# Moving the second layer norm's last step ahead of the last up-projection group on VectorE

## The chip, the cores and the metric

The kernel runs on all 8 cores of one Trainium2 chip. Each core takes 2 of the 16 sequences of 4,096 tokens and runs the same program on them; no core needs anything of another. The metric is the device time of the slowest core, in microseconds (us), lower being better.

## The reference

One layer on x of shape (16, 4096, 1024): a state-space mixer, a residual with layer norm, a quantized feed-forward block, and a second residual with layer norm. Cut to what matters:

```python
def fixed_quant(x, width, frac_width):
    scale = jnp.float32(2.0 ** frac_width)
    imax = jnp.float32(2 ** (width - 1) - 1)
    imin = jnp.float32(-2 ** (width - 1))
    return jnp.clip(jnp.round(x * scale), imin, imax) / scale

def ssm(x):                                   # d_model 1024, state 128
    u, gate = split(x @ W_in.T)
    b_t = u @ W_state.T
    dt_t = minimum(softplus(u @ W_dt.T + b_dt), 10)
    decay = exp(-dt_t * (softplus(A_log) + 1e-4))
    h = scan(h = decay * h + (1 - decay) * b_t)
    return ((h @ W_C.T) * silu(gate) + x * D) @ W_out.T

def ffn(x):                                   # 1024 -> 4096 -> 1024
    h = fixed_quant(x, 8, 4) @ fixed_quant(w1, 8, 6).T + fixed_quant(b1, 8, 6)
    h = relu(fixed_quant(h, 8, 4))
    return fixed_quant(h, 8, 4) @ fixed_quant(w2, 8, 6).T + fixed_quant(b2, 8, 6)

x = layernorm(x + ssm(x))
x = layernorm(x + ffn(x))
```

## The kernel before

Everything is kept transposed: features on the 128 partitions, tokens along the free dimension. A core has 8,192 tokens. Stage A (the first 840 us or so) runs the mixer over 16 tiles of 512 tokens and stores x + ssm(x) as bf16 in DRAM (`r1s`). Then the feed-forward weights are loaded and quantized. Stage B, which holds the change, runs over 32 tiles of 256 tokens.

Stage B is a software pipeline over `it` from -1 to 32 (line 563). In one round three tiles are in work:

- tile `t1 = it + 1`: first layer norm. TensorE sums the tile and its squares with a vector of ones (lines 576 to 580), VectorE makes mean and variance rows (`rows_and_s`: L515, L520, L525), ScalarE the inverse deviation (L531, L534), TensorE spreads both rows over 128 partitions into two PSUM banks (`emit_bcasts`), and VectorE subtracts and multiplies (`emit_apply`: L552 and L558, 8 instructions each, here on `x_sb`). Then it is quantized into `xq_sb` (L646, L651, L657, twice 4 each).
- tile `t2 = it`: up-projection, 32 groups of 8 matmuls (`w1q`, `xq_sb`), in 8 sub-groups (`gsub` 0 to 7) of 4 groups. Each group fills one PSUM bank, and VectorE takes a sub-group with 4 instructions of L706, 4 of L713 and 4 of L721, which writes `hq_sb`. There is one `hq_sb`, and the down-projection of the next round waits for the last of its writes (`hq_vd`, line 592).
- tile `t3 = it - 1`: down-projection, 8 groups of 32 matmuls (`w2q`, `hq_sb`), each taken by one VectorE instruction (L594, with the residual) and one ScalarE square (L601). Then the sums and rows of the second layer norm follow, the spreading of its rows (`emit_ln2_rows`), and its last step, `emit_ln2_apply`: 8 of L552 and 8 of L558 that write `ob`, and one transfer of `ob` to `outT`.

Each engine runs its own list of instructions strictly in the order in which the program emits them; `wait` puts a semaphore wait in front of the next one. In one round TensorE's list is: sums for t1, down-projection of t3 (with the spreading for t1 after the fourth group), sums for t3, up-projection of t2, with the spreading of t3's rows after sub-group 6.

PSUM has 8 banks, handed out in turn by `take_bank` (line 185): a bank's next user waits for the last VectorE or ScalarE instruction that read it. A full round takes 48 banks (2 for the sums of t1, 8 + 2 in the down-projection, 2 for the sums of t3, 32 + 2 in the up-projection), so the turns are the same each time. Counting back 8 from the first bank of the down-projection: 2 for the sums of the next t1, 4 for sub-group 7, and 2 for the spread rows of t3. So the first group of the down-projection takes the bank that held the spread mean (`bmb2`), which `emit_apply` frees after its eighth L552, and the second group the bank of the spread inverse deviation (`brs2`), freed after the eighth L558.

Of the kernel before, what the change touches and what calls it, by code (L numbers as in the profile page):

```python
# [34 lines left out]
def build_nc(debug=False):  # L35
# [110 lines left out]
    with contextlib.ExitStack() as st:  # L146
# [14 lines left out]
        def wait(eng, sem, val, force=False, selfdep=False):  # L161
            if val is None or val <= 0:
                return
            if not force and not selfdep and own_sem.get(eng) == sem:
                return
            if not force and waited[eng].get(sem, 0) >= val:
                return
            waited[eng][sem] = max(waited[eng].get(sem, 0), val)
            emit(eng, lambda E, s=sems[sem], v=val: E.wait_ge(s, v))  # L169
# [4 lines left out]
        def op(eng, fn, inc=None, inck=1):  # L174
            if inc is None:
                emit(eng, fn)
                return None
            cnt[inc] += inck
            emit(eng, lambda E, f=fn, s=sems[inc], k=inck: f(E).then_inc(s, k))
            return cnt[inc]  # L180
# [13 lines left out]
        def free_bank(b, sem, val):  # L194
            bank_owner[b] = (sem, val)

        def mm_group(lhs_rhs, out_ap, pre_waits=()):
            b = take_bank()
            for s_name, v in pre_waits:
                wait("T", s_name, v)  # L200
            n = len(lhs_rhs)
            for i, (lhs, rhs) in enumerate(lhs_rhs):
                kw = dict(start=(i == 0), stop=(i == n - 1))
                if i == n - 1:
                    tv = op("T", lambda E, l=lhs, r=rhs, o=out_ap(b), kw=kw:
                            E.matmul(o, l, r, **kw), inc="tm")  # L206
                else:
                    op("T", lambda E, l=lhs, r=rhs, o=out_ap(b), kw=kw:
                       E.matmul(o, l, r, **kw))  # L209
            return b, tv  # L210
# [4 lines left out]
        def ln_slice(b, T):  # L215
            return pb[b][:, 0:T]
# [4 lines left out]
        def dma(eng, q, out_ap, in_ap, pre=()):  # L221
            for s_name, v in pre:
                wait(eng, s_name, v)
            return op(eng, lambda E, o=out_ap, i=in_ap: E.dma_start(out=o, in_=i),
                      inc=q, inck=16)
# [312 lines left out]
        def emit_bcasts(rows, rows_vd, sv):  # L538
            mr, tr, vr, rr = rows
            bmb, tv_mb = mm_group([(ones_row[:], mr[0:1, :])],  # L540
                                  lambda b: ln_slice(b, TB),
                                  pre_waits=[("vd", rows_vd)])
            brs, tv_rs = mm_group([(ones_row[:], rr[0:1, :])],
                                  lambda b: ln_slice(b, TB),
                                  pre_waits=[("sd", sv)])
            return bmb, brs, tv_rs

        def emit_apply(src_chunks, dst_chunks, bmb, brs, tv_rs):
            wait("V", "tm", tv_rs)
            for c in range(DC):  # L550
                vv1 = op("V", lambda E, c=c, b=bmb, s=src_chunks[c], d=dst_chunks[c]:
                         E.tensor_tensor(out=d, in0=s, in1=ln_slice(b, TB),  # L552
                                         op=ALU.subtract), inc="vd")
            free_bank(bmb, "vd", vv1)
            wait("V", "vd", vv1, selfdep=True)
            for c in range(DC):
                vv2 = op("V", lambda E, c=c, b=brs, d=dst_chunks[c]:
                         E.tensor_tensor(out=d, in0=d, in1=ln_slice(b, TB),  # L558
                                         op=ALU.mult), inc="vd")
            free_bank(brs, "vd", vv2)  # L560
            return vv2

        for it in range(-1, NTB + 1):
# [3 lines left out]
            do3 = 0 <= t3 < NTB  # L567
# [100 lines left out]
            def emit_ln2_rows():  # L668
                rows2_vd, sv2 = ln2_rows[0]
                return emit_bcasts(rows2, rows2_vd, sv2)  # L670

            def emit_ln2_apply(bcasts):
                bmb2, brs2, tvrs2 = bcasts
                if t3 >= 1 and out_store[t3 - 1] is not None:
                    wait("V", "qo", out_store[t3 - 1])
                src2 = [r2_sb[:, c, :] for c in range(DC)]
                dst2 = [ob[:, c, :] for c in range(DC)]
                apply2_vd = emit_apply(src2, dst2, bmb2, brs2, tvrs2)
                if debug and t3 == 0:
                    dma("Y", "qd", dbg["hq0"].rearrange("(c p) t -> p c t", p=128),  # L680
                        hq_sb[:, :, :], pre=[("vd", st3["hq_vd"])])
                colp = slice(t3 * TB, (t3 + 1) * TB)
                dstap = outT.rearrange("(c p) t -> p c t", p=128)[:, :, colp]
                out_store[t3] = dma("Y", "qo", dstap, ob[:, :, :],
                                    pre=[("vd", apply2_vd)])
# [3 lines left out]
            if do2:  # L689
                p2 = t2 % 2  # L690
                hq_vd = None
                for gsub in range(HC // 4):
                    groups = []
                    for j in range(4):
                        hc = gsub * 4 + j
                        mlist = [(w1q[:, k, hc * 128:(hc + 1) * 128],
                                  xq_sb[:, p2, k, :]) for k in range(DC)]
                        groups.append(mm_group(mlist, lambda bb: ln_slice(bb, TB),
                                               pre_waits=[("vd", state[t2]["xq_vd"])]))
                    wait("V", "vd", prev_htmp_v[0], selfdep=True)  # L700
                    wait("V", "sd", prev_htmp_s[0])
                    for j in range(4):
                        b, tv = groups[j]
                        hc = gsub * 4 + j
                        wait("V", "tm", tv)
                        v = op("V", lambda E, b=b, hc=hc, j=j: E.tensor_scalar(  # L706
                            out=htmp8b[:, j, :], in0=ln_slice(b, TB),
                            scalar1=b1q16[:, hc:hc + 1], scalar2=16.0,
                            op0=ALU.add, op1=ALU.mult), inc="vd")
                        free_bank(b, "vd", v)  # L710
                    wait("V", "vd", v, selfdep=True)
                    for j in range(4):
                        v = op("V", lambda E, j=j: E.tensor_scalar(  # L713
                            out=htmp8b[:, j, :], in0=htmp8b[:, j, :],
                            scalar1=MAGIC, scalar2=MAGIC,
                            op0=ALU.add, op1=ALU.subtract), inc="vd")
                    prev_htmp_v[0] = v
                    wait("V", "vd", v, selfdep=True)
                    for j in range(4):
                        hc = gsub * 4 + j  # L720
                        v = op("V", lambda E, j=j, hc=hc: E.tensor_scalar(  # L721
                            out=hq_sb[:, hc, :], in0=htmp8b[:, j, :],
                            scalar1=127.0, scalar2=0.0,
                            op0=ALU.min, op1=ALU.max), inc="vd")
                    hq_sd = None
                    prev_htmp_v[0] = v
                    if gsub == 6 and do3:
                        ln2_bcasts = emit_ln2_rows()
                state[t2]["hq_vd"] = v
                if do3:  # L730
                    emit_ln2_apply(ln2_bcasts)
            if 0 <= it + 2 < NTB and "sq1_sd" not in state[it + 2]:
                emit_sq1(it + 2)

# [42 lines left out]
def _get_nc():  # L777
    if "nc" not in _NC_CACHE:
        _NC_CACHE["nc"] = build_nc()
    return _NC_CACHE["nc"]  # L780
# [39 lines left out]
```

How the kernel before makes its waits and increments, by code:

```python
        def wait(eng, sem, val, force=False, selfdep=False):  # L161
            if val is None or val <= 0:
                return
            if not force and not selfdep and own_sem.get(eng) == sem:
                return
            if not force and waited[eng].get(sem, 0) >= val:
                return
            waited[eng][sem] = max(waited[eng].get(sem, 0), val)
            emit(eng, lambda E, s=sems[sem], v=val: E.wait_ge(s, v))
# [4 lines left out]
        def op(eng, fn, inc=None, inck=1):  # L174
            if inc is None:
                emit(eng, fn)
                return None
            cnt[inc] += inck
            emit(eng, lambda E, f=fn, s=sems[inc], k=inck: f(E).then_inc(s, k))
            return cnt[inc]
```

## Time and profile before

| what | us |
|---|---|
| median of 2 runs | 3577.29 |
| the two runs | 3529.95 and 3624.64 |
| the profiled execution | 3522.64 |
| its span on the slowest core (core 5) | 3521.1 |
| spans of all 8 cores | 3510.2 to 3521.1 |

The profiled execution is another one than the two timed runs. Its span is the time from the first to the last instruction of the slowest core, and 1.54 us lie around it. PE is TensorE, DVE VectorE, ACT ScalarE, SP the SyncE queue that issues the transfers of stage B. All timelines below are core 5's.

### The profile page before, as it was taken

What the parts mean: (1) busy time and instruction counts of PE and PEld (TensorE: products, weight loads), DVE (VectorE), ACT (ScalarE), POOL (GpSimd) and SP (SyncE); (2) the same over time, 40 slices, a digit from 0 to 9 for tenths busy, and PEclk for the clock granted to TensorE, in tenths of its full rate; (3) what the DMA queues carried; (4) which work ended last, traced back from release to release, by engine and by line L of the source; (5) the groups of instructions that cost most, each with busy time, mean ns of one, the idle gap of its engine ahead of it and who ended that gap; (6) DMA issues with size and microseconds to landing.
All of it is one profiled execution on the core that took longest, in us unless ns stands there. A gap on an engine that the chain in (4) does not pass through costs nothing.

```text
span 3521.1 us, 55365 instructions; the slowest of 8 cores (3510.2 to 3521.1 us)
## 1 busy us (share of the span) xinstructions
PE 2893.1 (82%) x21120; PEld 2099.4 (60%) x21120; DVE 2017.8 (57%) x5836; ACT 466.7 (13%) x979; POOL 19.0 (1%) x26
## 2 busy tenths in 40 slices
PE   2999999994058888888888888888888888888888
PEld 1444444441036776677667776776677766766776
DVE  0344433444876556666665566666655566666655
ACT  1322223320011100010001010100011001000100
POOL 0000000000000000000000000000000000000000
PEclk9999999997569999999999999999999999999999
DMA  8133223324710000000000000000000000000000
GB/s 117 25 48 48 41 39 42 48 36 119 250 60 19 19 19 19 25 19 19 19 25 25 19 19 25 19 19 19 19 31 19 19 25 19 19 19 19 25 13 25
DMA packets 109811, 128.10 MB, mean 36 GB/s; under 512 B 3936, under 2 KB 102240, under 8 KB 108528
## 3 DMA queue, kind: packets, MB, share of 16 engines
q1 hardware_dynamic: 71936, 83.89, 7.5%
q0 software_dynamic: 20976, 23.89, 5.8%
q10 hardware_dynamic: 16640, 16.78, 2.2%
q8 instruction: 173, 2.83, 0.3%
q14 instruction: 86, 0.70, 0.1%
HBM read 98.07 MB, written 50.33 MB: 42 GB/s over the span
## 4 chain that ended last, share of the span: by engine, by line
PE 67%; DVE 24%; issue 3%; DMA 2%; another core or an unknown queue 2%; DVEq 1%; ACT 0%; ACTq 0%; SPq 0%
PE pb L209 60%; PE pb L206 8%; DVE htmp8b L706 4%; DVE htmp8b L713 3%; DVE hq_sb L721 3%; DVE x_sb L552 2%; DVE x_sb L558 2%; DVE ob L552 2%; DVE htmp8b L651 2%; DVE htmp8b L646 2%; DVE xq_sb L657 2%; DMA wstage_a<-w1T 1%; DMA wstage_a<-w2T 1%; DVEq L169 1%
## 5 line engine op out<-in xcount | busy, mean ns | idle before, releaser
L209 PE MATMUL pb<-hq_sb,w2q 128*128 128x256 bf16 x7936 | 964.7, 284 | 187.9 <-DVE ob L552 173.3
L209 PE MATMUL pb<-xq_sb,w1q 128*128 128x256 bf16 x7168 | 950.9, 281 | 176.9 <-DVE x_sb L558 54.3
L209 PEld LDWEIGHTS pb<-hq_sb,w2q 128*128 128x128 bf16 x7936 | 803.9, 102 | 329.5 <-issue 206.3
L209 PEld LDWEIGHTS pb<-xq_sb,w1q 128*128 128x128 bf16 x7168 | 707.2, 101 | 325.2 <-issue 228.0
L594 DVE SCALAR_TENSOR_TENSOR r_sb<-pb,b2q,x_sb 128x256 bf16<-128x256 f32 x256 | 123.9, 484 | 765.8 <-PE pb L206 765.8
L209 PE MATMUL pb<-xb,winT_sb 128*128 128x512 bf16 x1792 | 430.2, 380 | 62.1 <-DMA xb<-xT 62.1
L706 DVE TENSOR_SCALAR htmp8b<-pb,b1q 128x256 f32<-128x256 f32 x1024 | 424.9, 476 | 42.4 <-DVE hq_sb L721 35.1
L209 PEld LDWEIGHTS pb<-xb,winT_sb 128*128 128x128 bf16 x1792 | 175.0, 98 | 275.3 <-issue 68.6
L206 PE MATMUL pb<-xq_sb,w1q 128*128 128x256 bf16 x1024 | 287.2, 280 | 0.0
L721 DVE TENSOR_SCALAR hq_sb<-htmp8b 128x256 bf16<-128x256 f32 x1024 | 230.6, 289 | 28.2 <-DVE htmp8b L713 0.9
L713 DVE TENSOR_SCALAR htmp8b<-htmp8b 128x256 f32<-128x256 f32 x1024 | 230.7, 289 | 27.8 <-DVE htmp8b L706 0.5
L388 DVE TENSOR_TENSOR r_sb<-pb,xb 128x512 bf16<-128x512 f32 x128 | 88.5, 692 | 244.0 <-PE pb L206 244.0
L209 PE MATMUL pb<-z_sb,woutT_sb 128*128 128x512 bf16 x896 | 216.7, 382 | 9.5 <-DVE z_sb L420 9.5
L531 ACT ACTIVATE row<-row,cb_eps 1x256 f32<-1x256 f32 x64 | 32.5, 507 | 1427.0 <-DVE row L525 1414.0
L601 ACT ACTIVATE sqb<-r_sb 128x256 bf16<-128x256 bf16 x256 | 106.6, 416 | 839.0 <-DVE r_sb L594 839.0
L209 PEld LDWEIGHTS pb<-z_sb,woutT_sb 128*128 128x128 bf16 x896 | 88.1, 98 | 117.2 <-issue 13.0
L209 PE MATMUL pb<-r1ld,ones_bf 128*1 128x256 bf16 x224 | 31.1, 281 | 152.9 <-DMA r1ld<-r1s 152.7
L333 DVE TENSOR_SCALAR ld_t<-sp_t,negrate 128x512 f32<-128x512 f32 x16 | 7.8, 486 | 203.9 <-ACT sp_t L329 203.9
L312 ACT CAST u_bf<-pb 128x512 bf16<-128x512 f32 x128 | 74.9, 585 | 373.4 <-PE pb L206 373.4
L209 PEld LDWEIGHTS pb<-r1ld,ones_bf 128*1 128x1 bf16 x224 | 16.6, 85 | 165.0 <-issue 160.3
L206 PEld LDWEIGHTS pb<-xq_sb,w1q 128*128 128x128 bf16 x1024 | 103.2, 101 | 14.5
L507 ACT ACTIVATE sqb<-r1ld 128x256 bf16<-128x256 bf16 x256 | 81.4, 399 | 193.4 <-DMA r1ld<-r1s 193.4
(91 smaller groups left out, 1838.6 us busy)
## 6 DMA issues: line engine op xcount, KB each, us to landing
outT<-ob SPq DMA_DIRECT2D x32, 1024.0 KB, 4.5
xb<-xT POOLq DMA_DIRECT2D x16, 1024.0 KB, 17.6
r1s<-r_sb ACTq DMA_DIRECT2D x16, 1024.0 KB, 9.2
r1ld<-r1s SPq DMA_DIRECT2D x32, 512.0 KB, 4.2
wstage_a<-w1T SPq DMA_DIRECT2D x4, 2048.0 KB, 10.1
wstage_b<-w1T SPq DMA_DIRECT2D x4, 2048.0 KB, 10.9
wstage_a<-w2T SPq DMA_DIRECT2D x4, 2048.0 KB, 9.3
wstage_b<-w2T SPq DMA_DIRECT2D x4, 2048.0 KB, 8.7
```

The lines of the kernel that those rows point to most:

```text
L206: E.matmul(o, l, r, **kw), inc="tm")
L209: E.matmul(o, l, r, **kw))
L312: sv = op("S", lambda E, b=b, e=e, p=par: E.copy(out=u_bf[:, p, e, :], in_=full(b)), inc="sd")
L388: vv = op("V", lambda E, b=b, e=e, p=parp, xp=tp % 3: E.tensor_tensor(out=r1_sb[:, p, e, :], in0=full(b), in1=xb[:, xp, e, :], op=ALU.add) ...
L507: sqv = op("S", lambda E, c=c, p=p: E.activation(out=sqb1[:, c, :], in_=r1ld[:, p, c, :], func=AF.Square), inc="sd")
L552: E.tensor_tensor(out=d, in0=s, in1=ln_slice(b, TB), op=ALU.subtract), inc="vd")
L558: E.tensor_tensor(out=d, in0=d, in1=ln_slice(b, TB), op=ALU.mult), inc="vd")
L594: r2_vd = op("V", lambda E, b=b, e=e, p=p3: E.scalar_tensor_tensor(out=r2_sb[:, e, :], in0=ln_slice(b, TB), scalar=b2q[:, e:e + 1], in1=x1 ...
L601: sq2_sds.append(op("S", lambda E, e=e: E.activation(out=sqb2[:, e, :], in_=r2_sb[:, e, :], func=AF.Square), inc="sd"))
L706: v = op("V", lambda E, b=b, hc=hc, j=j: E.tensor_scalar(out=htmp8b[:, j, :], in0=ln_slice(b, TB), scalar1=b1q16[:, hc:hc + 1], scalar2=16 ...
L713: v = op("V", lambda E, j=j: E.tensor_scalar(out=htmp8b[:, j, :], in0=htmp8b[:, j, :], scalar1=MAGIC, scalar2=MAGIC, op0=ALU.add, op1=ALU. ...
L721: v = op("V", lambda E, j=j, hc=hc: E.tensor_scalar(out=hq_sb[:, hc, :], in0=htmp8b[:, j, :], scalar1=127.0, scalar2=0.0, op0=ALU.min, op1 ...
```

## The change

Before, `emit_ln2_rows` was called after sub-group 6 and `emit_ln2_apply` after sub-group 7, at the end of the up-projection. Now both are called after sub-group 6. So the 16 VectorE instructions of the second layer norm's last step, and the transfer of `ob`, are emitted ahead of the 12 VectorE instructions of sub-group 7. Rounds 1 to 31 are changed (31 of them); in round 32 there is no up-projection, and the call at line 688 is as before.

```diff
                     if gsub == 6 and do3:
-                        ln2_bcasts = emit_ln2_rows()
+                        emit_ln2_apply(emit_ln2_rows())
                 state[t2]["hq_vd"] = v
-                if do3:
-                    emit_ln2_apply(ln2_bcasts)
```

VectorE's list at the end of round 2, before (every later round is alike, and round 1 but for the wait on `qo`). The rows begin with the last part of sub-group 6 (`L721` is the write of `hq_sb`); `vd`, `tm` and `qo` are the semaphores of VectorE, TensorE and the output transfers.

```order
L721 TENSOR_SCALAR hq_sb<-htmp8b 128x256 [waits vd]
L721 TENSOR_SCALAR hq_sb<-htmp8b 128x256 x3
L706 TENSOR_SCALAR htmp8b<-pb,b1q_47 128x256 [waits vd,tm]
L706 TENSOR_SCALAR htmp8b<-pb,b1q_47 128x256 [waits tm] x3
L713 TENSOR_SCALAR htmp8b<-htmp8b 128x256 [waits vd]
L713 TENSOR_SCALAR htmp8b<-htmp8b 128x256 x3
L721 TENSOR_SCALAR hq_sb<-htmp8b 128x256 [waits vd]
L721 TENSOR_SCALAR hq_sb<-htmp8b 128x256 x3
L552 TENSOR_TENSOR ob<-r_sb,pb 128x256 [waits qo]
L552 TENSOR_TENSOR ob<-r_sb,pb 128x256 x7
L558 TENSOR_TENSOR ob<-ob,pb 128x256 [waits vd]
L558 TENSOR_TENSOR ob<-ob,pb 128x256 x7
```

The same place now, from the same row of sub-group 6:

```order
L721 TENSOR_SCALAR hq_sb<-htmp8b 128x256 [waits vd]
L721 TENSOR_SCALAR hq_sb<-htmp8b 128x256 x3
L552 TENSOR_TENSOR ob<-r_sb,pb 128x256 [waits qo,tm]
L552 TENSOR_TENSOR ob<-r_sb,pb 128x256 x7
L558 TENSOR_TENSOR ob<-ob,pb 128x256 [waits vd]
L558 TENSOR_TENSOR ob<-ob,pb 128x256 x7
L706 TENSOR_SCALAR htmp8b<-pb,b1q_47 128x256 [waits tm] x4
L713 TENSOR_SCALAR htmp8b<-htmp8b 128x256 [waits vd]
L713 TENSOR_SCALAR htmp8b<-htmp8b 128x256 x3
L721 TENSOR_SCALAR hq_sb<-htmp8b 128x256 [waits vd]
L721 TENSOR_SCALAR hq_sb<-htmp8b 128x256 x3
L515 TENSOR_SCALAR row_0_53<-pb 1x256 [waits tm]
```

The block of L552 and L558 on `ob` stood behind sub-group 7 and now stands ahead of it; its first instruction has a wait on TensorE (`tm`) of its own, and the first L706 of sub-group 7 has lost its wait on VectorE's earlier writes. What followed (L515, the rows for t1) now follows sub-group 7 directly.

TensorE's list at the start of the down-projection of round 2, before: the sums of the squares for t1, then the first two groups and the start of the third.

```order
L209 MATMUL pb<-sqb_85,ones_bf 1x256 [waits vd,sd]
L209 MATMUL pb<-sqb_85,ones_bf 1x256 x6
L206 MATMUL pb<-sqb_85,ones_bf 1x256
L209 MATMUL pb<-hq_sb,w2q 128x256 [waits vd]
L209 MATMUL pb<-hq_sb,w2q 128x256 x30
L206 MATMUL pb<-hq_sb,w2q 128x256
L209 MATMUL pb<-hq_sb,w2q 128x256 [waits vd]
L209 MATMUL pb<-hq_sb,w2q 128x256 x30
L206 MATMUL pb<-hq_sb,w2q 128x256
```

The same place now:

```order
L209 MATMUL pb<-sqb_85,ones_bf 1x256 [waits vd,sd]
L209 MATMUL pb<-sqb_85,ones_bf 1x256 x6
L206 MATMUL pb<-sqb_85,ones_bf 1x256
L209 MATMUL pb<-hq_sb,w2q 128x256 [waits vd]
L209 MATMUL pb<-hq_sb,w2q 128x256 x30
L206 MATMUL pb<-hq_sb,w2q 128x256
L209 MATMUL pb<-hq_sb,w2q 128x256 x31
L206 MATMUL pb<-hq_sb,w2q 128x256
```

TensorE's matmuls keep their order. The first group of the down-projection waits on VectorE in both; the wait in front of the second group (for the eighth L558) is gone, as the first group's wait now covers it.

## Rows read from the trace of the kernel before

**Rows 1.** The page: span, busy times, and the chain that ended last.

```profile
span 3521.1 us, 55365 instructions; the slowest of 8 cores (3510.2 to 3521.1 us)
...
PE 2893.1 (82%) x21120; PEld 2099.4 (60%) x21120; DVE 2017.8 (57%) x5836; ACT 466.7 (13%) x979; POOL 19.0 (1%) x26
...
PE 67%; DVE 24%; issue 3%; DMA 2%; another core or an unknown queue 2%; DVEq 1%; ACT 0%; ACTq 0%; SPq 0%
```

**Rows 2.** Waits: engine, line <- waited for: us in total, times, longest us.

```profile
DVE r_sb L594 <- PE pb L206: 765.8, 255, 4.8
...
PE pb L209 <- DVE ob L552: 173.3, 29, 6.3
...
PE pb L209 <- DVE hq_sb L721: 14.6, 3, 5.2
```

**Rows 3.** Timeline, end of one up-projection: start us, us, engine, line, [idle before <-releaser].

```profile
2070.78 0.93 PE L209 MATMUL pb<-r1ld,ones_bf 128*1 128x256 bf16 x7
...
2071.10 0.90 DVE L721 TENSOR_SCALAR hq_sb<-htmp8b 128x256 bf16<-128x256 f32 x4
...
2072.18 1.66 DVE L706 TENSOR_SCALAR htmp8b<-pb,b1q 128x256 f32<-128x256 f32 x4 [0.18 <-DVE hq_sb L721]
...
2072.41 0.27 PE L206 MATMUL pb<-sqb,ones_bf 128*1 128x256 bf16 x1
2073.95 0.90 DVE L713 TENSOR_SCALAR htmp8b<-htmp8b 128x256 f32<-128x256 f32 x4
2074.95 0.90 DVE L721 TENSOR_SCALAR hq_sb<-htmp8b 128x256 bf16<-128x256 f32 x4
2075.77 2.73 DVE L552 TENSOR_TENSOR ob<-r_sb,pb 128x256 f32<-128x256 bf16 x8
2078.60 2.74 DVE L558 TENSOR_TENSOR ob<-ob,pb 128x256 f32<-128x256 f32 x8
...
2078.64 5.69 PE L209 MATMUL pb<-hq_sb,w2q 128*128 128x256 bf16 x31 [5.96 <-DVE ob L552]
2081.26 0.41 DVE L515 TENSOR_SCALAR row<-pb 1x256 f32<-1x256 f32 x1
```

**Rows 4.** TensorE's timeline, down-projections that waited for hq_sb, rounds 1, 31, 32.

```profile
1057.88 5.77 PE L209 MATMUL pb<-hq_sb,w2q 128*128 128x256 bf16 x31 [5.20 <-DVE hq_sb L721]
...
3410.56 5.33 PE L209 MATMUL pb<-hq_sb,w2q 128*128 128x256 bf16 x31 [5.13 <-DVE hq_sb L721]
...
3475.98 5.06 PE L209 MATMUL pb<-hq_sb,w2q 128*128 128x256 bf16 x31 [4.26 <-DVE hq_sb L721]
```

**Rows 5.** Line L706 alone: durations (ns min/median/max), and what it waited for.

```profile
L706 DVE TENSOR_SCALAR htmp8b<-pb,b1q x1024: 462/475/485, 1027.1 to 3473.3; 128x256 f32<-128x256 f32 x171
...
  DVE hq_sb L721: 35.1, 197
  PE pb L206: 7.1, 31
```

**Rows 6.** VectorE's timeline: the longest waits in front of L706.

```profile
2150.95 1.66 DVE L706 TENSOR_SCALAR htmp8b<-pb,b1q 128x256 f32<-128x256 f32 x4 [0.53 <-DVE hq_sb L721]
...
2928.23 1.66 DVE L706 TENSOR_SCALAR htmp8b<-pb,b1q 128x256 f32<-128x256 f32 x4 [0.53 <-PE pb L206]
```

**Rows 7.** Stretches: length, busy PE, PEld, DVE, ACT, POOL, PEclk, DMA share, GB/s.

```profile
2076.00:2076.80 0.80, 0.00 (x0) 0.00 (x0) 0.80 (x4) 0.00 (x0) 0.00 (x0) 0.65 0.00 0
...
2082.40:2083.20 0.80, 0.80 (x7) 0.55 (x5) 0.31 (x1) 0.40 (x1) 0.00 (x0) 0.58 1.01 345
...
2084.20:2110.00 25.80, 25.80 (x232) 22.48 (x230) 3.39 (x7) 2.92 (x7) 0.00 (x0) 1.00 0.05 17
```

**Rows 8.** TensorE's timeline after its longest wait in stage B's first rounds.

```profile
1012.89 2.27 PE L206 MATMUL pb<-row,ones_row 1*128 1x256 f32 x4 [9.73 <-DVE row L525]
...
1018.30 0.93 PE L209 MATMUL pb<-xq_sb,w1q 128*128 128x256 bf16 x7
```

**Rows 9.** The page: the output transfer, KB each, us to landing.

```profile
outT<-ob SPq DMA_DIRECT2D x32, 1024.0 KB, 4.5
```

## The prediction

> **What bounds the kernel now.** I read the page first, then the waits, then the timeline of one round, then the clock by stretches. The page gives a span of 3521.1 us with TensorE busy 82% and a chain that ended last of 67% TensorE and 24% VectorE [rows 1]: two engines share the path, and the question is which of them holds it where the change is made. The waits say it in two places. In the down-projection VectorE waits for TensorE: 255 times in front of L594, 765.8 us in all [rows 2]; from 2084.2 to 2110.0 TensorE is busy for all of the 25.80 us [rows 7]. At the start of the down-projection TensorE waits for VectorE: 29 times for `ob` L552, 173.3 us in all, and 3 times for `hq_sb` L721, 14.6 us [rows 2]. In the up-projection before it VectorE is behind TensorE and never rests: in front of its 1,024 L706 it waited 35.1 us for its own L721 before (197 pieces of some 0.18) and only 7.1 us for TensorE [rows 5].
>
> The timeline shows the end of a round [rows 3]. TensorE ends its last matmul, the sums for t1, at 2072.41 + 0.27 = 2072.68. VectorE only starts sub-group 7 at 2072.18. It writes the last `hq_sb` at 2074.95 + 0.90 = 2075.85, and goes on with the eight L552 on `ob` (to 2078.50). The first down-projection matmul starts at 2078.64, after 5.96 us of idle. Its weights and data were complete at 2075.85; what held it was its PSUM bank, which is the one with the spread mean that L552 reads. A round is thus one chain, first VectorE's work, then TensorE's 8 groups. From round 1 to round 31 the starts of the down-projection are (3410.56 - 1057.88) / 30 = 78.4 us apart [rows 4].
>
> **What the change removes.** The bank is free before sub-group 7 is even taken, so the wait for `ob` goes. What is late next is `hq_sb`. Had nothing else moved, TensorE would start 0.15 us after its last write, as it did in round 31, where no sums for t1 stand between and the bank is another one: there the wait was for L721 [rows 4]. That is 2075.85 + 0.15 = 2076.00, and 2078.64 - 2076.00 = 2.64 us would be won in each of 29 rounds. I take the 0.15 from the difference of 2078.64 and L552's end, 0.14, and round up.
>
> **What the change adds.** VectorE's list now holds 16 more instructions ahead of sub-group 7, and the last write of `hq_sb` stands behind them. Their price, from starts: from the first L552 to what follows the last L558, 2081.26 - 2075.77 = 5.49 us [rows 3]. Two joints change. The L552 follows an L721 at 0.82 us from that block's start (2075.77 - 2074.95), where the L706 followed at 1.08 (2072.18 - 2071.10), because L706 overwrites `htmp8b` and waits for its last reader; behind L558 that wait is long over. So the last write of `hq_sb` comes later by 0.82 + 5.49 - 1.08 = 5.23 us: in the round shown at 2075.85 + 5.23 = 2081.08, and TensorE starts at 2081.23 instead of 2078.64.
>
> Net, per round with the bank wait: 5.23 - 2.64 = 2.59 us later; 29 rounds (the count in [rows 2]) make 75.1 us. The down-projections of rounds 31 and 32 never waited for `ob`, but for `hq_sb` [rows 4], since those rounds have no sums for t1 and the banks fall otherwise; they only pay: 2 x 5.23 = 10.5 us. The down-projection of round 1 follows a round without a second layer norm (5.20 us of idle, unchanged [rows 4]). Sum: 75.1 + 10.5 = 85.6 us.
>
> **Is it hidden or given back?** VectorE has no hole ahead of sub-group 7: the gap is the 0.18 us counted above, and the two longest in front of any L706 read late in the rounds are 0.53 us [rows 3, 6]. Behind the start of the down-projection nothing gives it back: TensorE is busy without a break there [rows 7], and VectorE, which waits 3 us in front of each L594, is not late for anything in it. The rows for t1 (L515 and on) follow sub-group 7 at 2081.0 instead of 2081.26, and are wanted by TensorE only after its fourth group. Everything up to the next round's end shifts by the same 2.59 us.
>
> The other edits I cost at nothing. The L552's new wait on TensorE is for two spreading products that TensorE issues ahead of sub-group 7, and in the round shown it had finished even sub-group 7 and started the sums for t1 by 2070.78 [rows 3]; if every such wait cost what the L706's does, 0.18 us, it would be 31 x 0.18 = 5.6 us. The wait that disappears from the second group costs nothing before: the eighth L558 ends at 2081.34, and that group starts after 2084. SyncE's transfer of `ob` starts some 4 us earlier and takes 4.5 us [rows 9], then beside sub-group 7 instead of beside the first group of the down-projection; the 1,024 L706 ran in 462 to 485 ns whatever stood beside them [rows 5], which bounds the 12 instructions at 12 x 0.023 = 0.3 us a round.
>
> **The clock.** The pause of TensorE grows from 5.96 to 8.55 us. The granted clock leaves 1.00 between 2076.0 and 2076.8, more than 3 us after the last matmul, and returns between 2082.4 and 2083.2, about 4.3 us into the new work [rows 7]; at 1.2 GHz for that long the first group took 5.69 us, while a group at 2.4 GHz starts every 3.5. The fall is inside the pause already, so a longer pause has no second fall to give. Whether the return comes later after a longer pause is unknown; the nearest row is the pause of 9.73 us before 1012.89, after which the full rate is back at 1018.30 [rows 8], 5.4 us on instead of 4.3. Half of that 1.1 us is lost: 0 to 0.55 us for 31 rounds, 0 to 17 us. The other end is below nothing: the pause of 5.13 us was followed by 5.33 us, one of 5.20 by 5.77 [rows 4], so the groups scatter by some 0.4 us; averaged over 31 rounds I allow 3 us of gain. I take 0, as 29 like rounds say more than one of other work.
>
> The profiled execution then takes 3522.64 + 85.6 = 3608.2 us; from the faster of the two timed runs, 3529.95, it would be 3615.6. I predict 3611. The median shown, 3577.29, lies between runs of 3529.95 and 3624.64, so a timed run of the same program can stand 2.7% above another; against such a median the new time is +1%, against like runs +2.4%.
>
> **The rivals.**
>
> *The bank wait was the whole loss (faster).* If the 16 instructions found room on VectorE ahead of sub-group 7, only the gain would remain: 29 x 2.64 = 76.6 us, 3522.64 - 76.6 = 3446 us. For it: the 173.3 us in the waits' row of `ob`, which look recoverable. Its point of decision is the idle time of VectorE ahead of sub-group 7; it turns to a gain when this exceeds 2.59 us a round. Against it: 0.18 us in the round shown, 0.53 at most. The Trainium skill (Perfetto Trace Analysis, section Optimizing Tensor Performance, on matmuls) says that independent groups should rotate through the banks so that emptying one overlaps the next group's matmuls; by that rule an earlier release is a gain. The trace agrees that the bank was what came last [rows 2, 3], but not that its release was the only thing outstanding: the data came 2.65 us ahead of it, and now comes after it. Chance 0.03.
>
> *The shift is smaller than it looks (within 2%).* If the joints cost less or part of the shift is taken up, for example 0.5 us a round by a shorter stretch at 1.2 GHz or by TensorE's waits in the next up-projection, 85.6 falls to about 70 us: 3593. Nothing in the rows supports a take-up, but 2%, about what a measurement of this kernel can tell from no change, is 70.5 us and near. It is also what comes out if the timed runs lie unequally. Chance 0.18.
>
> *The longer pause costs clock as well (slower by more).* 0.55 us x 31 = 17 us on top: 3625. Chance 0.12, against one row of other work and 29 of this.
>
> *My forecast:* 3611, with a range of its own of 3600 to 3620 for the one execution. Chance 0.67.
>
> **How the numbers follow.** Slower by over 2%: the forecast and the clock's rival, 0.67 + 0.12 = 0.79; within 2%: 0.18; faster: 0.03. The low end takes in the smaller shift, with a few us below it: 3585. The high end has to hold the clock's 17 us and the spread that the two timed runs show: 3624.64 + 85.6 would be 3710, and half-way between the like runs' 3616 and that is 3663; I put it at 3690. Left out are the gain and the extreme of the spread.
>
> **What would show it.** Right: in the waits TensorE's row for `ob` L552 is gone, and one for `hq_sb` L721 with about 32 entries and 29 x 8.55 + 2 x 9.9 + 5.2 = 273 us stands in its place; the timeline has L552, L558, then L706, L713, L721 without a gap; starts of the down-projection are 81.0 us apart; TensorE's busy time is as before. Wrong in size: the first groups take 6.2 us and not 5.7. Wrong altogether: VectorE waits for TensorE in front of sub-group 7, or the pauses do not grow.

## The result and the profile after

The changed kernel is slower: 1.0263 times the kernel before, with a 95% interval of 1.0247 to 1.0279. Its median is 3618.86 us over 11 runs (3612.68 to 3753.94), that of the kernel before over its 10 runs 3563.87 (3516.71 to 3674.23); both kernels have executions in which the cores of a die run at a lower clock, and these are left out of all ratios here. Profiled against profiled it is 3615.04 against 3522.64, 92.4 us more, and 3613.5 against 3521.1 in the span. I had predicted 3611 us, from a sum of 85.6 us.

The page of the changed kernel, the lines that answer to [rows 1]:

```profile
span 3613.5 us, 55292 instructions; the slowest of 8 cores (3600.4 to 3613.5 us)
...
PE 2883.6 (80%) x21051; PEld 2084.7 (58%) x21120; DVE 2015.3 (56%) x5836; ACT 467.0 (13%) x979; POOL 19.0 (1%) x26
...
PE 54%; DVE 36%; issue 5%; DMA 2%; another core or an unknown queue 2%; DVEq 1%; ACT 0%; ACTq 0%; SPq 0%
```

VectorE does the same 5,836 instructions in the same time, and TensorE the same matmuls (69 of their records are missing), so its busy time tells little. What has moved is the chain: VectorE's share of it rises from 24% to 36%. A reader who looks at busy time alone sees nothing here. The waits, which answer to [rows 2]:

```profile
DVE r_sb L594 <- PE pb L206: 869.7, 256, 6.4
...
PE pb L209 <- DVE hq_sb L721: 273.1, 32, 10.4
```

The row of `ob` L552, 173.3 us, is gone, as the change intends. In its place `hq_sb` L721 has grown from 14.6 to 273.1 us. VectorE, for its part, waits 104 us more for TensorE in front of L594: before, its eight L558 (2.74 us a round) ran beside the first group of the down-projection, and now they are done ahead of it, so VectorE stands idle there.

The timeline of the end of one round, which answers to [rows 3]:

```profile
2102.66 0.90 DVE L721 TENSOR_SCALAR hq_sb<-htmp8b 128x256 bf16<-128x256 f32 x4
...
2103.48 2.73 DVE L552 TENSOR_TENSOR ob<-r_sb,pb 128x256 f32<-128x256 bf16 x8
2103.97 0.27 PE L206 MATMUL pb<-sqb,ones_bf 128*1 128x256 bf16 x1
2106.32 2.74 DVE L558 TENSOR_TENSOR ob<-ob,pb 128x256 f32<-128x256 f32 x8
2108.97 1.65 DVE L706 TENSOR_SCALAR htmp8b<-pb,b1q 128x256 f32<-128x256 f32 x4
2110.74 0.90 DVE L713 TENSOR_SCALAR htmp8b<-htmp8b 128x256 f32<-128x256 f32 x4
2111.74 0.90 DVE L721 TENSOR_SCALAR hq_sb<-htmp8b 128x256 bf16<-128x256 f32 x4
2112.56 0.41 DVE L515 TENSOR_SCALAR row<-pb 1x256 f32<-1x256 f32 x1
2112.79 6.46 PE L209 MATMUL pb<-hq_sb,w2q 128*128 128x256 bf16 x31 [8.54 <-DVE hq_sb L721]
```

The joints are the ones of the sum: L552 0.82 us after the L721 before it starts, L706 5.49 us after L552, the last `hq_sb` at 2112.64, TensorE 0.15 us later. TensorE had finished its sums at 2104.24. The pause is 8.54 us (8.52 in most rounds) where 8.55 was forecast.

What the sum does not have is in the first group behind the pause. Its matmuls took 5.69 us in [rows 3], and 6.46 here. Over the changed kernel they scatter:

```profile
2112.79 6.46 PE L209 MATMUL pb<-hq_sb,w2q 128*128 128x256 bf16 x31 [8.54 <-DVE hq_sb L721]
2194.55 4.87 PE L209 MATMUL pb<-hq_sb,w2q 128*128 128x256 bf16 x31 [8.52 <-DVE hq_sb L721]
2275.27 5.46 PE L209 MATMUL pb<-hq_sb,w2q 128*128 128x256 bf16 x31 [8.87 <-DVE hq_sb L721]
...
3496.76 5.69 PE L209 MATMUL pb<-hq_sb,w2q 128*128 128x256 bf16 x31 [10.36 <-DVE hq_sb L721]
...
3567.79 6.02 PE L209 MATMUL pb<-hq_sb,w2q 128*128 128x256 bf16 x31 [9.51 <-DVE hq_sb L721]
```

From 4.81 to 6.47 us, 5.95 on the mean of all 32 first groups on this core; before it was 5.06 to 5.78, mean 5.63. In the busy time of all down-projection matmuls this is 974.8 us against 964.7, first the changed kernel, then the one before (line, operation, out<-in, count | busy us, mean ns | idle before us and what ended it):

```profile
L209 PE MATMUL pb<-hq_sb,w2q 128*128 128x256 bf16 x7936 | 974.8, 286 | 273.1 <-DVE hq_sb L721 273.1
```

```profile
L209 PE MATMUL pb<-hq_sb,w2q 128*128 128x256 bf16 x7936 | 964.7, 284 | 187.9 <-DVE ob L552 173.3
```

The clock by stretches says why; columns as in [rows 7], the changed kernel at the group of 4.87 us:

```profile
2189.60:2190.40 0.80, 0.00 (x0) 0.00 (x0) 0.80 (x3) 0.00 (x0) 0.00 (x0) 1.00 0.00 0
2190.40:2191.20 0.80, 0.00 (x0) 0.00 (x0) 0.80 (x4) 0.00 (x0) 0.00 (x0) 0.55 0.00 0
...
2196.80:2197.60 0.80, 0.80 (x7) 0.59 (x5) 0.00 (x0) 0.05 (x1) 0.00 (x0) 0.68 0.00 0
```

and at the group of 6.46 us:

```profile
2108.00:2108.80 0.80, 0.00 (x0) 0.00 (x0) 0.80 (x4) 0.00 (x0) 0.00 (x0) 0.85 0.00 0
...
2116.80:2117.60 0.80, 0.80 (x5) 0.58 (x4) 0.00 (x0) 0.00 (x0) 0.00 (x0) 0.50 0.00 0
...
2118.40:2119.20 0.80, 0.80 (x8) 0.62 (x7) 0.00 (x0) 0.00 (x0) 0.00 (x0) 0.75 0.00 0
```

In the first, the clock is back some 2.8 us into the new work, which begins at 2194.55. In the second the work begins at 2112.79; 4 us into it the clock is still at 0.50, its level of 1.2 GHz, and it is back only after some 6 us, between 2118.4 and 2119.2. It falls inside the pause both times, so the longer pause has no second fall; what differs is when it returns. The starts of the down-projections of rounds 1 and 31 are (3496.76 - 1055.43) / 30 = 81.38 us apart on the mean, against 78.42.

### The profile page after: what moved, and what is told of

It is laid out like the page before. It is cut to its first block, busy times and chain, and to the rows that moved or that the text cites. A ratio compares the mean times of both kernels' runs of the same rounds, so it can differ in the third digit from the quotient of the medians.

```text
span 3613.5 us, 55292 instructions; the slowest of 8 cores (3600.4 to 3613.5 us)
## 1 busy us (share of the span) xinstructions
PE 2883.6 (80%) x21051; PEld 2084.7 (58%) x21120; DVE 2015.3 (56%) x5836; ACT 467.0 (13%) x979; POOL 19.0 (1%) x26
## 3 DMA queue, kind: packets, MB, share of 16 engines
q8 instruction: 173, 2.83, 0.3%
## 4 chain that ended last, share of the span: by engine, by line
PE 54%; DVE 36%; issue 5%; DMA 2%; another core or an unknown queue 2%; DVEq 1%; ACT 0%; ACTq 0%; SPq 0%
PE pb L209 48%; DVE htmp8b L706 8%; PE pb L206 6%; DVE htmp8b L713 5%; DVE hq_sb L721 5%; DVE x_sb L552 2%; DVE x_sb L558 2%; DVE ob L552 2%; DVE ob L558 2%; DVE htmp8b L651 2%; DVE htmp8b L646 2%; DVE xq_sb L657 2%; DMA wstage_a<-w1T 1%; DMA wstage_a<-w2T 1%
## 5 line engine op out<-in xcount | busy, mean ns | idle before, releaser
L209 PE MATMUL pb<-hq_sb,w2q 128*128 128x256 bf16 x7936 | 974.8, 286 | 273.1 <-DVE hq_sb L721 273.1
L209 PE MATMUL pb<-xq_sb,w1q 128*128 128x256 bf16 x7168 | 927.6, 276 | 187.0 <-DVE x_sb L558 54.3
L209 PEld LDWEIGHTS pb<-xq_sb,w1q 128*128 128x128 bf16 x7168 | 690.5, 99 | 338.7 <-issue 253.9
L594 DVE SCALAR_TENSOR_TENSOR r_sb<-pb,b2q,x_sb 128x256 bf16<-128x256 f32 x256 | 123.9, 484 | 869.7 <-PE pb L206 869.7
L706 DVE TENSOR_SCALAR htmp8b<-pb,b1q 128x256 f32<-128x256 f32 x1024 | 424.8, 476 | 36.5 <-DVE hq_sb L721 33.1
L206 PE MATMUL pb<-xq_sb,w1q 128*128 128x256 bf16 x1024 | 282.1, 276 | 0.0
L721 DVE TENSOR_SCALAR hq_sb<-htmp8b 128x256 bf16<-128x256 f32 x1024 | 230.7, 289 | 28.1 <-DVE htmp8b L713 0.9
L206 PEld LDWEIGHTS pb<-xq_sb,w1q 128*128 128x128 bf16 x1024 | 101.4, 99 | 12.8
```

Source lines behind the costliest of these rows:

```text
L594: r2_vd = op("V", lambda E, b=b, e=e, p=p3: E.scalar_tensor_tensor(out=r2_sb[:, e, :], in0=ln_slice(b, TB), scalar=b2q[:, e:e + 1], in1=x1 ...
L706: v = op("V", lambda E, b=b, hc=hc, j=j: E.tensor_scalar(out=htmp8b[:, j, :], in0=ln_slice(b, TB), scalar1=b1q16[:, hc:hc + 1], scalar2=16 ...
L721: v = op("V", lambda E, j=j, hc=hc: E.tensor_scalar(out=hq_sb[:, hc, :], in0=htmp8b[:, j, :], scalar1=127.0, scalar2=0.0, op0=ALU.min, op1 ...
```

## The experiments

Each kernel ran beside the kernel before on one chip, and each ratio is against it.

### Half of the step moved

VectorE's 8 subtractions stand ahead of sub-group 7, the 8 multiplications behind it (`emit_ln2_sub` and `emit_ln2_mul` are the two halves of `emit_ln2_apply`; the edit is shown against the kernel before). This frees the first bank early and puts only half of the work ahead of `hq_sb`.

```diff
                     if gsub == 6 and do3:
-                        ln2_bcasts = emit_ln2_rows()
+                        ln2_subbed = emit_ln2_sub(emit_ln2_rows())
                 state[t2]["hq_vd"] = v
                 if do3:
-                    emit_ln2_apply(ln2_bcasts)
+                    emit_ln2_mul(*ln2_subbed)
```

> The 8 subtractions (L552) of the second layer norm's last step stand ahead of sub-group 7, the 8 multiplications (L558) behind it. My theory (one chain, VectorE's list up to the last write of hq_sb, then TensorE): hq_sb comes later by 0.82 + 2.83 - 1.08 = 2.57 us, the bank wait of 2.64 us goes, so 29 x (-0.07) + 2 x 2.57 = +3 us against the kernel before; pause of TensorE 5.9 us, first group of the down-projection about 5.6 us. Rival (any wait for the bank removed is a gain): faster by up to 76 us. Rival (taking VectorE away from sub-group 7 costs as in the changed kernel, whatever the bank): about half of its +93, that is +46 us.

It ran twice, the second time for an interval:

> The kernel with the subtractions ahead of sub-group 7 and the multiplications behind it once more, for an interval. My sum says +3 us; its first look had first groups of the down-projection 0.25 us longer than before's, 31 of them 8 us, so I now expect +3 to +11 us, a ratio of 1.001 to 1.003. The rivals stand as they did: -76, or +46.

Neither set gave one: three executions in all can be counted, 3530.2, 3531.6 and 3523.95 us, against 3517.4 to 3528.6 for the kernel before in the same two sets. So it stands within some 10 us of the kernel before. That is too coarse to test the +3 of the sum, but both rivals, -76 and +46 us, are out. The timeline (L556 is here the subtraction, L716 the first and L731 the last step of a sub-group, L565 the multiplication):

```profile
2073.96 0.90 DVE L731 TENSOR_SCALAR hq_sb<-htmp8b 128x256 bf16<-128x256 f32 x4
2074.77 2.73 DVE L556 TENSOR_TENSOR ob<-r_sb,pb 128x256 f32<-128x256 bf16 x8
...
2077.42 1.65 DVE L716 TENSOR_SCALAR htmp8b<-pb,b1q 128x256 f32<-128x256 f32 x4
...
2080.19 0.90 DVE L731 TENSOR_SCALAR hq_sb<-htmp8b 128x256 bf16<-128x256 f32 x4
2081.00 2.73 DVE L565 TENSOR_TENSOR ob<-ob,pb 128x256 f32<-128x256 f32 x8
...
2081.24 5.96 PE L209 MATMUL pb<-hq_sb,w2q 128*128 128x256 bf16 x31 [5.70 <-DVE hq_sb L731]
```

TensorE now waits for `hq_sb`, and starts only 0.26 us less late than it did for the bank (5.70 us of pause against 5.96): the same number of VectorE instructions stands ahead of it, 12 + 8, in the other order. The 8 subtractions cost 2.65 us here, with an L716 behind them, and not 2.83 as with the multiplications behind them; the first group takes 5.96 us and not 5.69, which gives the gain back.

### The bank wait taken away in the old order

`bank_rr` is the counter by which `take_bank` hands out the banks; here it is moved on by two ahead of the down-projection.

```diff
                 sq2_sds = []
+                if do1 and t3 >= 1:
+                    bank_rr[0] += 2
                 for e in range(DC):
```

> The order of before; the down-projection skips two banks in rounds 2 to 30, so that its first group takes a bank of sub-group 7 and not the one with the spread mean. My theory: TensorE waits for hq_sb only and starts 0.15 us after its last write, 2.64 us earlier in 29 rounds: -76.6 us against before (about 3444 for a run at 3520), pause 3.3 us instead of 5.96. If a shorter pause also keeps part of the clock, as the pauses of 4.26 and 5.13 us with first groups of 5.06 and 5.33 us hint, up to 1 us more a round: -105. Rival (the chain has another wait right behind the bank's): 0 to -20 us.

Measured: 0.974 (0.9719 to 0.9761), -92 us on 3524; it took 3430.7 and 3431.9 us. The wait for `ob` is gone, and VectorE does its 16 instructions beside the running down-projection (L723 is the last write of `hq_sb`):

```profile
2112.25 0.90 DVE L723 TENSOR_SCALAR hq_sb<-htmp8b 128x256 bf16<-128x256 f32 x4
2113.07 2.73 DVE L552 TENSOR_TENSOR ob<-r_sb,pb 128x256 f32<-128x256 bf16 x8
...
2113.30 5.21 PE L209 MATMUL pb<-hq_sb,w2q 128*128 128x256 bf16 x31 [3.64 <-DVE hq_sb L723]
```

So the bank wait was real. The pauses are 2.65 us shorter, which is the sum's -76.6 us, and the other 15 us are the clock's: the first groups of rounds 2 to 30 take 5.17 us on the mean and not 5.66, some 0.5 us less. The changed kernel went for this gain and paid for it twice over.

### The same banks skipped in the changed kernel

The edit above in the changed kernel.

> The changed kernel with the same two banks skipped. My theory: the bank was free long before hq_sb in the changed kernel, so nothing changes against it: +93 us against before, pause 8.52 us. Rival (the changed kernel still loses to the banks): it comes down towards before.

Measured: 1.0252 (1.0226 to 1.0277), the changed kernel's ratio within the intervals; TensorE waits for `hq_sb` 32 times and 272.6 us in all (core 1), against 273.1. In the changed kernel the banks hold nothing up.

### The step two sub-groups early

```diff
-                    if gsub == 6 and do3:
+                    if gsub == 5 and do3:
```

> The second layer norm's last step stands ahead of sub-group 6 and not only of sub-group 7. My theory: VectorE's list ahead of the last hq_sb is equally long, and VectorE has no gap in it, so this equals the changed kernel: +93 us against before, within 10. Rival (the cost comes from what stands next to sub-group 7, or from a place where VectorE waits for TensorE): another time than the changed kernel, by 30 us or more.

Measured: 1.0242 (1.022 to 1.0264), again the changed kernel's time. What moves is where TensorE stands still:

```profile
2095.43 2.73 DVE L552 TENSOR_TENSOR ob<-r_sb,pb 128x256 f32<-128x256 bf16 x8
2098.27 2.80 DVE L558 TENSOR_TENSOR ob<-ob,pb 128x256 f32<-128x256 f32 x8
2098.31 0.93 PE L209 MATMUL pb<-xq_sb,w1q 128*128 128x256 bf16 x7 [2.18 <-DVE ob L552]
...
2101.21 1.65 PE L209 MATMUL pb<-xq_sb,w1q 128*128 128x256 bf16 x7 [1.87 <-DVE ob L558]
...
2108.63 5.21 PE L209 MATMUL pb<-hq_sb,w2q 128*128 128x256 bf16 x31 [2.15 <-DVE hq_sb L721]
```

One pause of 8.5 us has become three shorter ones: by the waits 2.1 and 1.8 us on the mean in front of two up-projection groups that now wait for the spread rows' banks, and 3.1 us in front of the down-projection. The starts of the rounds stay 81.0 us apart on the mean, although the clock falls in other places (in the round shown it is already down in the up-projection, where the seven matmuls at 2101.21 take 1.65 us and not 0.93). The chain runs through VectorE there, so TensorE's pauses are only where its slack shows.

### The clock taken out of the changed kernel

TensorE gets 56 matmuls to do in the pause. They write to the first bank of the down-projection, which the group behind them starts anew.

```diff
-        def mm_group(lhs_rhs, out_ap, pre_waits=()):
+        def mm_group(lhs_rhs, out_ap, pre_waits=(), fill=0):
             b = take_bank()
+            for _ in range(fill):
+                op("T", lambda E, b=b: E.matmul(ln_slice(b, TB), w2q[:, 0, 0:128],
+                                                w1q[:, 0, 0:TB], start=True, stop=True))
...
-                                     pre_waits=[("vd", st3["hq_vd"])])
+                                     pre_waits=[("vd", st3["hq_vd"])],
+                                     fill=56 if e == 0 and do1 and t3 >= 1 else 0)
```

> The changed kernel with 56 added matmuls (w2q by w1q, 128x256, each overwritten by the group that follows) in the first bank of the down-projection, between the sums for t1 and the wait for hq_sb, in rounds 2 to 30. They start when the eighth L552 frees the bank, about 2.1 us after the last sum, and fill the pause until just before hq_sb is written. My theory (the 8.52 us pause itself is VectorE's, the 7 us over my sum are TensorE's clock): the clock stays at 1.00, the first group takes 3.5 us instead of 5.96 on average, so -2.4 x 29 = -70 us against the changed kernel, +23 against before; the starts of the down-projection are 81.4 - 2.4 = 79.0 us apart. Rival (the first group is slow for another reason, its operands or the transfer of ob beside it): no change, or slower by the added matmuls.

Measured: 1.0105 (1.0085 to 1.0125), +37 us against before and so 56 less than the changed kernel, where I had expected 70 less. Most rounds go as expected (L200 is the added matmuls, L725 the last write of `hq_sb`, L212 the group behind):

```profile
2090.20 6.27 PE L200 MATMUL pb<-w1q,w2q 128*128 128x256 bf16 x56 [2.10 <-DVE ob L555]
...
2095.57 0.90 DVE L725 TENSOR_SCALAR hq_sb<-htmp8b 128x256 bf16<-128x256 f32 x4
2096.39 0.41 DVE L518 TENSOR_SCALAR row<-pb 1x256 f32<-1x256 f32 x1
2096.62 3.54 PE L212 MATMUL pb<-hq_sb,w2q 128*128 128x256 bf16 x31
```

The group takes 3.54 us and starts 0.15 us after the last `hq_sb`; 78.8 us lie between the rounds' starts. In 6 of the 29 rounds the added matmuls take 7.94 us and not 6.27; five of these six end intervals of 80.1 to 80.5 us, and the first, in round 2, stands behind the unchanged round 1. That first one in the timeline, and then the clock (columns as in [rows 7]):

```profile
1139.40 7.94 PE L200 MATMUL pb<-w1q,w2q 128*128 128x256 bf16 x56 [2.08 <-DVE ob L555]
```

```profile
1140.40:1143.20 2.80, 2.80 (x15) 1.91 (x13) 2.80 (x10) 0.00 (x0) 0.00 (x0) 0.50 0.05 14
...
1144.40:1147.00 2.60, 2.60 (x26) 2.32 (x25) 2.28 (x9) 0.00 (x0) 0.00 (x0) 1.00 0.69 230
```

After the 2.1 us in which the bank is not free yet, the clock falls to 0.50 about 1 us into the added matmuls, and they end only after `hq_sb` is written. So the clock was taken out in most rounds, not in all, and six such rounds are some 9 us of the 14 that are missing. The rest lies outside the change: in the profiled execution the first down-projection starts at 1065.51 us, where the changed kernel's starts at 1055.43. What stands ahead of it is the same in both kernels and differs from core to core (1051.6 to 1065.5 us over the 8 cores here). From the first start to the last, the rounds took 2448.5 us against 2512.4, 63.9 less.

### The clock taken out of the kernel with skipped banks

The two edits together in the old order, with 26 added matmuls.

> The kernel with the skipped banks (the order of before) and 26 such matmuls in its shorter pause. My theory: first group 3.5 us instead of 5.2, so -1.65 x 29 = -48 us against the skipped banks alone, about -140 against before. With the clock taken out of both, the difference between this kernel and the changed kernel with 56 added matmuls is the pure shift of VectorE's list: 5.23 us a round for 31 rounds, 162 us. Rival (the order on VectorE has another price, in its instructions beside a busy TensorE): the difference departs from 162 by over 15 us.

Measured: 0.9601 (0.9582 to 0.9621), -141 us against before as expected. Against the changed kernel with added matmuls this is 1.0105 - 0.9601 = 5.04% of about 3525, 178 us, one us beyond the 15 that I had allowed around 162. In rounds in which neither has a fall of the clock, the starts are 78.8 and 73.6 us apart: 5.2 us, the 5.23 of the sum. The traces account for the other 16. From the first start of a down-projection to the last, the two kernels took 2448.5 and 2278.7 us, 169.7 apart, which is the 162 and the 6 rounds above (some 9 us). The remaining 9.5 us lie ahead of the first down-projection (1065.51 against 1056.04 us on the two profiled cores), where the programs are the same. The rival, another price of the order on VectorE, finds nothing in these rounds.

### A version that beats both

With the chain known (VectorE from the last L594 to the last `hq_sb`, then TensorE's down-projection), work can be moved out of VectorE's part to where VectorE does have idle time, between the L594. The first layer norm's last step and the quantization go in halves (`emit_ln1_half`, whose body is left out here, does one half of both).

```diff
                     if e == 3 and do1:
                         bmb1, brs1, tvrs1 = emit_bcasts(rows1, rows1_vd, sv1)
+                    if e == 4 and do1:
+                        emit_ln1_half(0, r2_vd)
...
             if do1:
-                if do3:
-                    wait("V", "vd", r2_vd, selfdep=True)
-                apply1_vd = emit_apply(src1, dst1, bmb1, brs1, tvrs1)
...
+                if not do3:
+                    emit_ln1_half(0, None)
+                emit_ln1_half(1, r2_vd if do3 else None)
```

> The kernel with the skipped banks, and the first layer norm's last step and quantization in two halves: chunks 0 to 3 (20 instructions) behind the fifth L594, inside the down-projection, chunks 4 to 7 where all stood. My theory (a round is VectorE's list from the last L594 to the last hq_sb, plus TensorE's down-projection): VectorE's part gets shorter by half of 11.5 us, 5.8 us in 30 rounds, while the down-projection has 3 us of VectorE's idle time a group to take it: -174 us against the skipped banks, about -265 against before. Rival (TensorE's up-projection, 32 x 0.87 us plus its waits, takes over as the bound): less, no more than -100 against the skipped banks.

Measured: 0.9205 (0.9179 to 0.9232), -280 us. TensorE's up-projection doesn't take over: in front of its first step of a sub-group VectorE waits 7.1 us for TensorE in all, as before. The 15 us more than expected fit the clock again: in 15 of 29 rounds the first group takes 3.54 us. In one of them, shown here, the clock stays at 1.00 from 2027.0 to 2044.6 (L735 is the last write of `hq_sb`):

```profile
2030.54 0.90 DVE L735 TENSOR_SCALAR hq_sb<-htmp8b 128x256 bf16<-128x256 f32 x4
2031.35 2.73 DVE L552 TENSOR_TENSOR ob<-r_sb,pb 128x256 f32<-128x256 bf16 x8
2031.58 3.54 PE L209 MATMUL pb<-hq_sb,w2q 128*128 128x256 bf16 x31 [3.29 <-DVE hq_sb L735]
```

The same pause of 3.29 us was followed by some 5.2 us in the kernel with skipped banks. Over rounds 2 to 30 the first groups take 4.60 us on the mean here, against 5.17 there. The rounds are 67.9 to 71.1 us apart.

All three together, with 26 added matmuls:

> Skipped banks, the first layer norm's step in two halves, and the 26 added matmuls in the pause. My theory: the three gains are separate terms of one chain and add up: the split's -280 against before, and about -48 for the clock as with the skipped banks alone, so about -325 against before, 3197 us, ratio 0.908. Rival (with VectorE's part shorter, TensorE's up-projection bounds the round, and the clock that fell in it returns the gain): -280 to -300.

Measured: 0.914 (0.9121 to 0.9158), -303 us, between the two and by the time alone nearer to the rival. But its bound, TensorE's up-projection, is not it: VectorE waits 7.9 us for TensorE in front of its first step of a sub-group, where it was 7.1 before. What fell short is the last term, about 23 us and not 48, because the split version had lost less to the clock: from round 2 to round 31 its rounds are 69.1 us apart on the mean, and here 68.1 (67.9 to 68.5).

## Why the prediction was right

*What is removed.* The bank wait was put at 2.64 us in 29 rounds. Removed alone, it gave 92 us where the sum has 76.6; the pause fell from 5.94 us (most rounds) to 3.29, which is 2.65. Right in mechanism and in size; the rest is the clock's.

*What is added.* 5.23 us of VectorE's work ahead of the last `hq_sb`, from 0.82 + 5.49 - 1.08. The first two stand in the timeline of the changed kernel to 0.01 us, and so does the whole: from the L721 of sub-group 6 to that of sub-group 7 it is 2111.74 - 2102.66 = 9.08 us now, and was 2074.95 - 2071.10 = 3.85, which is 5.23 more. That the order and not the place next to sub-group 7 sets the price is shown by the step moved one sub-group further (same time), and the half move agrees that only the work ahead of `hq_sb` counts (within some 10 us of no change).

*The net.* 2.59 us a round was forecast for the start of TensorE, and the pause grew from 5.94 to 8.52 us, by 2.58. For rounds 31 and 32 I had 5.23 each, and pauses of 10.36 and 9.51 against 5.13 and 4.26 are 5.23 and 5.25 more. The waits' row came out at 273.1 us and 32 entries, against 273 and about 32.

*The clock.* This term was mis-sized: nothing in the forecast, some 7 us measured. I took 0 us from a range of -3 to +17, on the ground that 29 like rounds say more than one of other work. They were alike because each followed a pause of 5.94 us, and the changed kernel has no such pauses. The first group takes 0.32 us longer on the mean, and all down-projection matmuls 974.8 - 964.7 = 10 us. By the starts of the rounds: 30 of them cover 88.7 us more than before, where 29 x 2.59 + 5.23 = 80.3 were forecast, 8.3 too few; the last round has 0.4 more, and what lies ahead of round 1 and behind round 32 is 1.9 us shorter. 85.6 + 6.8 = 92.4. My sign for a wrong size was a first group of 6.2 us; it came out at 5.95, about half-way from 5.7. The 3611 looks closer to 3615.04 than the sum was, partly by luck: the sum gives 3608.2 from the profiled execution, and 2.8 us were added for the other timed run. The rival on the clock was right about the sign and too high in the size, and the kernels with added matmuls show that it is the clock, since they bring the group to 3.54 us.

*The rival of a gain* failed as argued: VectorE has no idle time ahead of sub-group 7. It describes the right aim and the wrong place: the bank wait can be had without paying, by choosing another bank.

## What to carry to other kernels

A wait names what came last, not the only thing that was missing: before removing it, look up when the data of the waiting instruction were complete, and what the cure puts in front of them. On an engine that runs its list in order and never rests, moving work earlier delays all that follows by its full length; here 16 instructions went ahead of the one write that the other engine needed. A buffer conflict is cheaper cured by another buffer: two skipped banks, with no instruction moved, gave 2.6% where the move lost 2.6%.

## What I had not expected of the hardware

The time of TensorE's first group after a pause is not a function of the pause's length. After 8.52 us it took from 4.81 to 6.47 us in one execution. After 3.29 us it took 4.86 to 5.21 in most rounds of the kernel with skipped banks and 6.44 and 6.46 in two, and 3.54 in 15 of 29 rounds of the split version. So even a pause of 3.3 us loses some 1.7 us behind it in most rounds of the one kernel, and nothing in half of the rounds of the other. Filling the pause with matmuls whose result is thrown away gave 1.4% (0.974 to 0.9601) with the pause short, and 1.6% with it long; in 6 of 29 rounds the fall of the clock still came, about 1 us after the gap of 2.1 us had ended, with TensorE at full work.
